# Merged logits and rank matmuls, a new instruction order for loop, head and drain, t turned by TensorE in the drain, and 71 expert blocks a pass

## What was changed

Logits use one moving operand of 16 columns (both parts of the router weights) where it can, and VectorE adds the two halves with a reduction. Ranks become five matmuls over a row of flags padded by a zero tile. Every engine's tick list is put in a new order, with lists of their own for the head (`fill_tick`) and the drain (`drain_tick`); q, k, f1, probabilities and projections use other PSUM banks, and the second half of the attention output and its projection move from tick u+3 to u+2. In the drain, t is turned by TensorE into D0, and the f16 parts are made from there. An expert piece is split at tick u+2 and not u. A pass has 71 blocks. `two_passes` peels a partial step.

```diff
 def two_passes(eng, count, depth, tick, step):
-    assert count % step == 0 and depth <= step
+    peel = (count - 1) % step + 1
+    assert depth <= peel
     for k in range(2):
-        for u in range(k * count, k * count + step):
+        first = k * count + peel
+        for u in range(k * count, first):
             tick(Group(eng, u), None)
-        with eng.Fori(k * count + step, (k + 1) * count - 1, step) as i:
+        at = first % step
+        with eng.Fori(first - at, (k + 1) * count - at - 1, step) as i:
...
-    NBLK = TOK // BLK + E
+    NBLK = (TOK + E * (BLK - 1)) // BLK
...
             def logits(bank):
                 for j in range(T):
-                    n = 0
-                    for a, b in PARTS:
+                    for b in range(2):
                         for c in range(KC):
-                            last = pe.matmul(bank[:, j * E:(j + 1) * E], t_v[:, b, c, j], w_rs[:, a, c],
-                                             start=(n == 0), stop=(n == len(PARTS) * KC - 1))
-                            n += 1
+                            last = pe.matmul(bank[:, j * 2 * E:(j * 2 + 2 - b) * E], t_v[:, b, c, j],
+                                             w_rs[:, c, 0:2 - b].rearrange("p a e -> p (a e)"),
+                                             start=(b == 0 and c == 0), stop=(b == 1 and c == KC - 1))
                 return last

             def ranks(bank):
-                for j in range(T):
-                    for i in range(j + 1):
-                        pe.matmul(bank[:, j * 2 * E:(j + 1) * 2 * E],
-                                  ones_h[:, :] if i < j else before_h[:, :], picked[:, i],
-                                  start=(i == 0), stop=(i == j))
-                for i in range(T):
-                    last = pe.matmul(bank[:, T * 2 * E:(T + 1) * 2 * E], ones_h[:, :], picked[:, i],
-                                     start=(i == 0), stop=(i == T - 1))
+                F, flags = 2 * E, picked[:, :, :, :].rearrange("p j k e -> p (j k e)")
+                pe.matmul(bank[:, 0:(T + 1) * F], before_h[:, :], flags, start=True, stop=False)
+                for i in range(1, T + 1):
+                    last = pe.matmul(bank[:, i * F:(T + 1) * F], ones_h[:, :], flags[:, 0:(T + 1 - i) * F],
+                                     start=False, stop=(i == T))
                 return last
...
+            def drain_tick(u):
+                if m7.active(NG):
+                    if m1.active(NG):
+                        pe.wait_ge(whitened[1], m1.n(1))
+                    pe.wait_ge(t_ready, m7.n(1))
+                    transposed(row_out[:, m7.par(), :, TC:ID], D0, ALL).then_inc(t_drained, 1)
...
+                if m7.active(NG):
+                    pe.wait_ge(trlo_ready, m7.n(1))
+                    logits(D2[:, 512:1024]).then_inc(lg_done, 1)
...
-            pipeline(pe, NG, 8, tick, 10)
+            pipeline(pe, NG, 8, tick, 10, fill=fill_tick, drain=drain_tick)
```

In the drain ScalarE and VectorE make the parts from the turned tokens, and VectorE adds the merged logits everywhere:

```diff
+                    act.activation(t_v[:, 0], D0[:, :].rearrange("p (c j n) -> p c j n", c=KC, j=T), ACT.Copy).then_inc(trhi_ready, 1)
...
+                    dve.tensor_tensor(t_v[:, 1], D0[:, :].rearrange("p (c j n) -> p c j n", c=KC, j=T), t_v[:, 0], ALU.subtract).then_inc(trlo_ready, 1)
...
-                    dve.tensor_scalar(lg[:, :, :], D1[:, 0:512][:, 0:T * E].rearrange("p (j e) -> p j e", e=E), 1 / WS, None, ALU.mult).then_inc(top_step, 1)
+                    dve.tensor_reduce(lg[:, :, :], D2[:, 512:1024][:, 0:T * 2 * E].rearrange("p (j a e) -> p j e a", j=T, a=2), AX_X, ALU.add).then_inc(top_step, 1)
```

More of the change, by code:

```diff
@@ L224, in build_program @@
         oneh = sb("oneh", [P, T, 2, E])
-        picked = sb("picked", [P, T, 2, E], F16)
+        picked = sb("picked", [P, T + 1, 2, E], F16)
         pos = sb("pos", [P, T, 2, E])
@@ L337, in build_program @@
         pT_ready = [sem(f"pT_ready{i}") for i in range(2)]
-        pv_done = {i: sem(f"pv_done{i}") for i in (1,)}
-        oT_ready = {i: sem(f"oT_ready{i}") for i in (1,)}
+        pv_done = [sem(f"pv_done{i}") for i in range(2)]
+        oT_ready = [sem(f"oT_ready{i}") for i in range(2)]
         wo_done = sem("wo_done")
@@ L448, in expert_piece, with fill_tick @@
                     sp.dma_start(partial[ds(at[1], P), :], blank[:, 0, TC:ID]).then_inc(pad_zeroed, 16)
[L450 to L454, removed]
+            def fill_tick(u):
+                m0, m2, m3, m5, m6, m7 = (u.back(k) for k in (0, 2, 3, 5, 6, 7))
                 if m2.active(NG):
@@ L459, in tick @@
                     sp.dma_start_transpose(turned(x1s), in_line(x1r)).then_inc(x1_turned, 16)
+                if m0.active(NG, 1):
+                    row = m0.n(0, T)
+                    sp.dma_start(x_in[:, m0.par()], x_v[:, ds(row, T), :]).then_inc(x_loaded[m0.par()], 16)
+                if m5.active(NG):
+                    own_wait(sp, const_ready, (x2lo_ready, m5.n(1)))
+                    if m6.active(NG):
+                        own_wait(sp, const_ready, (f1_done[1], m6.n(1)))
+                    sp.dma_start_transpose(turned(x2s), in_line(x2r)).then_inc(x2_turned, 16)
+                if m6.active(NG):
+                    row = m6.n(0, T)
+                    sp.dma_start(x_res[:, :, :], x_v[:, ds(row, T), :]).then_inc(xres_loaded, 16)
+                if m2.active(NG):
+                    at = piece_rows(m2)
+                    if m3.active(NG):
+                        sp.wait_ge(piece_lo, m3.n(1))
+                    expert_piece(m2, at)
+                if m7.active(NG):
+                    own_wait(sp, const_ready, (trlo_ready, m7.n(1)))
+                    sp.dma_start_transpose(turned(tT), in_line(tr)).then_inc(t_turned, 16)
+            def tick(u):
+                m0, m2, m3, m5, m6, m7 = (u.back(k) for k in (0, 2, 3, 5, 6, 7))
+                if m2.active(NG):
+                    own_wait(sp, const_ready, (x1lo_ready, m2.n(1)))
+                    if m3.active(NG):
+                        own_wait(sp, const_ready, (v_done, m3.n(1)))
+                    sp.dma_start_transpose(turned(x1s), in_line(x1r)).then_inc(x1_turned, 16)
+                if m6.active(NG):
+                    row = m6.n(0, T)
+                    if m7.active(NG):
+                        sp.wait_ge(xn_ready, m7.n(0, 2, 2))
+                    sp.dma_start(x_res[:, :, :], x_v[:, ds(row, T), :]).then_inc(xres_loaded, 16)
+                if m0.active(NG, 1):
+                    row = m0.n(0, T)
+                    sp.dma_start(x_in[:, m0.par()], x_v[:, ds(row, T), :]).then_inc(x_loaded[m0.par()], 16)
                 if m5.active(NG):
@@ L465, in tick @@
                     sp.dma_start_transpose(turned(tT), in_line(tr)).then_inc(t_turned, 16)
[L466 to L470, removed]
+            def drain_tick(u):
+                m2, m3, m5, m6, m7 = (u.back(k) for k in (2, 3, 5, 6, 7))
+                if m2.active(NG):
+                    own_wait(sp, const_ready, (x1lo_ready, m2.n(1)))
+                    sp.dma_start_transpose(turned(x1s), in_line(x1r)).then_inc(x1_turned, 16)
                 if m6.active(NG):
                     row = m6.n(0, T)
+                    if m7.active(NG):
+                        sp.wait_ge(xn_ready, m7.n(0, 2, 2))
                     sp.dma_start(x_res[:, :, :], x_v[:, ds(row, T), :]).then_inc(xres_loaded, 16)
+                if m5.active(NG):
+                    own_wait(sp, const_ready, (x2lo_ready, m5.n(1)))
+                    sp.dma_start_transpose(turned(x2s), in_line(x2r)).then_inc(x2_turned, 16)
+                if m2.active(NG):
+                    at = piece_rows(m2)
+                    if m3.active(NG):
+                        sp.wait_ge(piece_lo, m3.n(1))
+                    expert_piece(m2, at)
             sp.dma_start(m_b1[:, :], mb1.rearrange("e (c p) -> p (e c)", p=P), allow_slow_non_contiguous=True).then_inc(w_loaded[3], 16)
@@ L478, in _ @@
             sp.wait_ge(const_ready, 1)
-            pipeline(sp, NG, 8, tick, 10)
+            pipeline(sp, NG, 8, tick, 10, fill=fill_tick, drain=drain_tick)
             zeroed = NG + NG // 2
@@ L499, in moe_tick @@
                     if b.has(NROW):
-                        sp.wait_ge(y_ready, b.n(1 - NROW))
+                        early = b.reg is not None and k == 0 and b.off < NROW
+                        sp.wait_ge(y_ready, b.n((2 if early else 1) - NROW))
                     row = sp.value_load(blk_row[0:1, ds(b.n(), 1)], min_val=0, max_val=ROWS - BLK)
@@ L534, in _ @@
             pool.memset(before_h[:, :], 1.0)
+            pool.memset(picked[:, T], 0.0)
             pool.memset(ident[:, :], 0.0)
@@ L591, in tick @@
                 if m6.active(NG):
+                    scatter(m6, 1)
                     scatter(m6, 2)
-            def drain_tick(u):
[L595 to L603, removed]
+                if m0.active(NG):
+                    pool.wait_ge(rinv_ready[1], m0.n(1))
+                    normalise(1).then_inc(prob_ready[1], 1)
```

(171 more changed lines are left out.)

1389 lines of the change are left out of this document (740 added, 649 removed).

## The program it belongs to

```python
x = x + gnn(_layernorm(x), adj, ...)      # mix by the normalised graph, LN, relu, attention with 4 heads,
                                          # LN, 256->512->256 gelu MLP, LN
x = x + moe(_layernorm(x), ...)
...
def _moe(tokens, router_w, w1, b1, w2, b2):
    logits = tokens @ router_w.T
    probs = softmax(logits); rw, re = top_k(probs, 2); rw = rw / rw.sum(-1)
    out = tokens
    for e in range(8):
        h = gelu(tokens @ w1[e] + b1[e]); y = h @ w2[e] + b2[e]
        out = out + combine[:, e:e+1] * y
```

## Baseline

| what | value |
|---|---|
| time, median of 3 | 1876.81 us (1874.99 to 1877.84) |
| profiled execution: own time, span | 1880.25 us, 1878.5 us |
| TensorE busy over the span | 1713.2 us (91%) |
| VectorE busy | 1613.5 us (86%) |
| ScalarE busy | 1452.0 us (77%) |
| GpSimd busy | 824.7 us (44%) |
| first expert block's transposes to the end | 1368.44 to 1878.5 us, 144 blocks |
| TensorE busy from 1320 to 1360 us | 2.69 of 40 us, granted clock 0.52 |

### Its profile

The page is one execution under the profiler, slowest core; times in us unless marked ns, Lnnn a source line. Parts: engine busy times, 40 slices in busy tenths (PEclk is TensorE's granted clock), DMA queues, the critical chain, the costliest instruction groups (busy, mean ns, idle before and its releaser), DMA issues.

```text
span 1878.5 us, 45740 instructions
## 1 busy us (share of the span) xinstructions
PE 1713.2 (91%) x13222; PEld 1316.6 (70%) x13223; DVE 1613.5 (86%) x4932; ACT 1452.0 (77%) x3544; POOL 824.7 (44%) x665
## 2 busy tenths in 40 slices
PE   6498999999999999999999999987089999899996
PEld 4366777777777777777777777664067787778775
DVE  5557799999999999999999999876668888788886
ACT  2468888888988888889888888865178998666664
POOL 0011123444344434443444353445436766566675
PEclk9899999999999999999999999998589999999998
DMA  5122244444444444445434543334545555477774
GB/s 131 48 48 52 65 85 112 109 102 109 111 105 102 107 119 103 97 109 122 100 97 107 126 102 81 94 87 119 141 144 178 175 168 164 150 228 234 229 233 124
DMA packets 349755, 231.01 MB, mean 123 GB/s; under 512 B 221291, under 2 KB 332909, under 8 KB 349552
## 3 DMA queue, kind: packets, MB, share of 16 engines
q1 hardware_dynamic: 323568, 162.54, 36.2%
q0 software_dynamic: 26112, 67.55, 10.3%
HBM read 99.49 MB, written 84.38 MB: 98 GB/s over the span
## 4 chain that ended last, share of the span: by engine, by line
PE 57%; DVE 27%; issue 8%; ACT 5%; DMA 2%; POOL 1%; SPq 1%; DVEq 0%; ACTq 0%; POOLq 0%
PE D L1893 11%; PE D L2087 11%; PE D L2069 10%; PE D L1903 10%; DVE st L923 6%; DVE oneh L1062 3%; PE D L2055 3%; PE D L1931 3%; PE D L1946 3%; DVE shifts L1413 2%; PE D L1918 2%; DVE xps L1047 2%; DMA tT<-tr 1%; DVE hb L1392 1%; DVE mv L929 1%
## 5 line engine op out<-in xcount | busy, mean ns | idle before, releaser
L563 POOL TENSOR_TENSOR prob<-prob,rinv 128x1024 f32<-128x1024 f32 x64 | 131.4, 2054 | 603.8 <-DVE rinv L1407 295.9
L569 POOL DMA_INDIRECT choice_rows<-row_out,slot_now x256 | 284.0, 1109 | 245.2 <-DVE row_out L1535 127.1
L2087 PE MATMUL D<-m_w,prob 128*128 x1728 | 222.1, 276 | 16.7 <-issue 13.3
L1893 PE MATMUL D<-w_f,hid 128*128 128x256 f32 x1024 | 229.6, 383 | 0.0
L1893 PEld LDWEIGHTS D<-w_f,hid 128*128 128x128 f32 x1024 | 196.9, 192 | 30.4
L2087 PEld LDWEIGHTS D<-m_w,prob 128*128 128x128 f16 x1728 | 157.2, 97 | 75.7 <-issue 48.7
L620 POOL DMA_INDIRECT partial_sums<-x,idx x144 | 163.5, 1136 | 99.6 <-DVE x L1813 60.1
L620 POOL DMA_INDIRECT out_dram<-x,idx x144 | 166.7, 1157 | 81.4 <-DVE x L1813 41.2
L643 ACT ACTIVATE prob<-prob,nmx 128x128 f32<-128x128 f32 x512 | 197.6, 393 | 4.8 <-DVE nmx L1097 4.7
L880 ACT ACTIVATE prob<-D,m_b 128x256 f16<-128x256 f32 x288 | 120.8, 470 | 90.4 <-PE D L2069 90.4
L1903 PE MATMUL D<-x2s,w_f 128*128 128x512 f16 x768 | 179.0, 384 | 4.5 <-DMA x2s<-x2r 3.0
(11 more groups left out here) (423 smaller groups left out, 4286.3 us busy)
## 6 DMA issues: line engine op xcount, KB each, us to landing
x_in<-in_x_dram SPq DMA_DIRECT2D x32, 512.0 KB, 5.3
x_res<-in_x_dram SPq DMA_DIRECT2D x32, 512.0 KB, 4.8
row_out<-choice_rows SPq DMA_DIRECT2D x36, 260.0 KB, 2.8
row_out<-choice_rows SPq DMA_DIRECT2D x36, 258.0 KB, 2.8
x<-choice_rows SPq DMA_DIRECT2D x18, 260.0 KB
x<-choice_rows SPq DMA_DIRECT2D x18, 258.0 KB
hb<-partial_sums SPq DMA_DIRECT2D x18, 256.0 KB
yb<-partial_sums SPq DMA_DIRECT2D x18, 256.0 KB, 3.7
```

The costliest lines, as they stand in the source:

```text
L563: return pool.tensor_tensor(prob[:, jj], prob[:, jj], rinv[:, jj].unsqueeze(2).to_broadcast([P, 8, P]), ALU.mult)
L569: pool.indirect_dma_start(out=slots[k], in_=row_out[:, g.par(), j, FROM[k]:FROM[k] + WIDTH[k]], in_offset=None, out_offset=bass.IndirectOf ...
L1893: last = pe.matmul(bank[:, j * D:(j + 1) * D], lhs[:, c, j * P:(j + 1) * P], w[:, c], start=False, stop=(j % 2 == 1 and c == chunks - 1))
L2087: last = pe.matmul(D2[:, b.par() * 512 + j * D:b.par() * 512 + (j + 1) * D], hS[:, b.par(), p, c, j * P:(j + 1) * P], m_w[:, 1, a, ds(e * ...
```

## Measured

The edit saved 1.4% of the run time.

The changed kernel took 1852.36 us (median; 1850.13 to 1853.62) against 1876.36 us before. The ratio is 0.9864, with a 95% interval of 0.9852 to 0.9876: 24 us, or 1.4%, faster.

A forecast was written before the change was run, and what follows sets the result against it. TensorE was taken as the limit in the graph layer's loop, VectorE close behind. Loop 19, drain 21, experts 7 and head 4 sum to 51 us, giving 1826 us; with 5 us kept back, 1831 us, range 1808 to 1860.

The forecast's parts named there:

- the drain: Last four groups in the chain: eight TensorE transposes of about 1.2 us replace a DMA of t; 4 x 5.3 = 21 us.
- the loop of the graph layer: Largest term, where TensorE is the limit: 0.8 us per group over about 24 groups, 19 us.
- the wait for the picked flags: Graph-layer loop: 0.27 us of waiting per group goes away.
- the discount for VectorE: Graph-layer loop: some 1.1 us per group counted as only 0.8 us, since VectorE bounds the gain.
- VectorE keeps its work and bounds the gain.: Graph-layer loop: VectorE, busy 581.44 of 600 us, keeps its work, so only 0.8 us per group is counted.
- The experts: Expert stage: 144 blocks take 510 us, 3.5 us each; two blocks fewer give 7 us.
- The head: Start of the kernel: its own order may fill some of TensorE's idle time, 4 us.
- The way to a slower kernel: Loop: 3 us of new idle time in each of 22 ticks, about 1892 us; slower by over 0.2%: chance 0.07.

## Afterwards

### Why the prediction was right or wrong

The forecast was 1831 us, from 51 us of gains less 5 us held back; the kernel took 1852.36 us, 24 us faster than before. The direction was right, and the time lies in the stated range of 1808 to 1860; the forecast gain is about double the measured one, mostly because of one term, the drain.

**Main cause of the measured gain: the loop of the graph layer.** Its tick fell from 37.453 to 36.549 us; over the 22 ticks of the loop that is 19.9 us, where the whole kernel gained 24. It fell because the router's logits and ranks take 0.41 us less of TensorE's time a tick, and because TensorE, which waited for VectorE's flags in every tick, no longer waits in the loop at all (0.49 us). The forecast had 0.8 us a tick and 19 us. It was right partly by luck: its parts were off in ways that cancelled. Logits were to give 0.25 us and gave 0.20; ranks were to give 0.65 and gave 0.21, since the busy time of short alternating matmuls had been added up (1.0 us) where their starts span 0.365 us; the wait for the picked flags was to give 0.27 us, its marked idle time, and gave 0.49, because the last matmuls of the step ahead also run out there; and the discount for VectorE, from 1.1 to 0.8 us, brought the sum close to the measured 0.90. The old kernel with the merged matmuls alone had a tick of 37.278 us (6.6 us faster in all), and the new order with the old matmuls one of 36.963 us. The order is therefore the larger part, 0.490 us a tick, and the merge gives its 0.414 us only on top of it.

**"VectorE keeps its work and bounds the gain."** This was true of the old order and false of the new one. With the merge alone VectorE was busy for 584.7 of 600 us, and TensorE's wait for its flags grew from 4.4 to 5.9 us. In the new order VectorE is busy for 551.2 us, with nearly the same work: two of its steps no longer coincide with additions on GpSimd (the one-hot comparisons took 39.1 us in 600 us of the loop before and 4.7 after), though a third one now does (12.3 us). The flags were done 0.06 us ahead of ranks before and 2.96 us after. How much of this is the stretched comparisons and how much the new places of flags and ranks in the lists is not shown: no run moved the GpSimd steps alone.

**The step that failed: the drain, "4 x 5.3 = 21 us" for turning t by TensorE and not by DMA.** The drain shortened by 2.2 us in the traces. In the prediction, the last groups run in one chain that holds a DMA of 6.2 to 6.7 us in each of four ticks, and eight transposes on TensorE of about 1.2 us replace it. The transposes did take 1.04 us (1.97 in the last tick). The mistake was to take the DMA's duration as a saving in each of four ticks, because the chain of waits named it in each. Three things took it back:
- With the DMA put back in the new drain, the kernel took only 3.6 us more. The DMA turned t beside f2 (the second feed-forward product) on TensorE; the transposes on TensorE must stand behind f2, the longest step of the tick (7 to 9 us). In the kernel before, too, TensorE stood still for the DMA in only three of the last four ticks, for 3.3, 6.2 and 15.1 us.
- The new drain order has its own cost, which the forecast didn't look for: from f2 of group 26 to f2 of group 31 it took 6.8 us longer than the old one, and gained 9.0 us only behind that. Each of five drain ticks reloads ScalarE's exp and ln tables between the two gelu steps, though nothing in between needs them, so two loads of 1.28 us lie ahead of the second gelu, and f2 waits for it (12.8 us in four waits). After such waits TensorE's granted clock was also lower, and the last three f2 took 8.2 to 9.1 us, where they take 7.07 at full clock. Without the reload the kernel took 0.9771 of the time before, against 0.9864, 17.5 us less, and the drain 18.5 us less. That is about what the drain was expected to give and didn't.
- In that faster drain the turn by TensorE is worth 9.6 us over the DMA (the same kernel with the DMA put back took that much more), still under half of 21.

**The experts.** Two blocks fewer were to give 7 us; alone they gave 5.3 us (interval 3.4 to 7.1), and 3.7 us in the trace of the changed kernel, where traces of the same experts differ by up to 4.8 us. The price of a block was about right for the second pass (3.9 us on average of six traces); in the first only about 1 us comes through, for a reason that stays open.

**The head.** It was to give 4 us and gave about 2 (2.6 in these traces; f2 of group 5 started at 388.3 to 390.5 us in the traces with the new head and at 390.2 to 391.6 with the old): by the f2 of group 0 it was 5.8 us ahead, but its own order has ticks of 38.7 us once all stages are full, where the old one had 37.7, and it lost 1 us in each of the next four.

**The way to a slower kernel**, new idle time on TensorE in the loop, did not come about: there is none. New idle time came in the drain.

### What to carry to other kernels

- A chain of waits names what came last in each tick, not what it saves to remove it. Before counting a wait n times, look at what comes next to last; moving the work onto the busiest engine's own list puts it behind all that stands there.
- When an order is planned anew, read it for what has no tile: table loads on ScalarE. One reload too many in each of five drain ticks cost 17.5 us in all, nearly as much as the whole gain of the loop.
- Where a step is merged on a full engine, first ask what it waits for next. The merge gave 0.175 us of its 0.41 a tick as long as TensorE had to wait for VectorE.

### What the runs showed of the hardware

- Some small VectorE instructions that began while GpSimd ran a `TENSOR_TENSOR` lasted until that one ended: a pair of comparisons on 32 elements took 2.44 us beside one of 2.38 us, and 0.27 us when apart; a `shifts` step on 4 elements took 1856 ns on average against 163 ns; in the changed kernel `nh`, a `TENSOR_SCALAR` with one tensor input, took 766 ns on average. It shows as busy time, not as a wait. Not every VectorE instruction was stretched: two statistics steps on 256 elements that began at 712.25 us, beside a GpSimd step of 711.25 to 713.14 us, took 0.74 us together, as they did at 709.20 us beside none (0.73). The Trainium skill, "GPSIMD Engine Reference", section "Specifications", says that the SBUF interfaces are shared with VectorE and that instructions with two SBUF inputs or in a 2-port mode contend. The traces agree for the first kind; whether `nh` is of the second, no run shows.
- A table load on ScalarE took 1283 ns in every case. The Trainium skill, "ScalarE: Activation LUTs", section "What ACT_TABLE_LOAD costs", gives about 1283 ns, which agrees, and about 1380 ns of drain on top, which the trace doesn't show: the load at 1289.16 us is followed by the gelu at 1290.46. The Trainium skill, "ScalarE: Activation LUTs", section "Table sets: the hidden batching unit", says that cheap functions are in every set; this fits the run without the reload, where the whitening ran between two gelu steps with no load.
- TensorE's mean granted clock was 0.77 in the 10 us after it had stood idle for 3.03 us, and 1.00 after 1.20 us; f2 took 8.86 and 7.07 us. Short waits in a drain thus cost more than their length.
